# An eight-core transformer layer: an earlier scatter issue, an earlier transform burst, and a last down pass by output tile

**Profiler page.** How to read it: one execution, slowest core, us unless ns; L and a number is a source line. 1 busy time by engine, 2 the same in 40 slices (tenths; PEclk the granted TensorE clock), 3 DMA queues, 4 the chain that set the end, 5 groups by cost and what they waited for, 6 DMA issues and landing times.

```text
span 1987.0 us, 24880 instructions; the slowest of 8 cores (1984.0 to 1987.0 us)
## 1 busy us (share of the span) xinstructions
PE 1920.2 (97%) x9948; PEld 881.1 (44%) x9948; DVE 496.6 (25%) x715; ACT 299.4 (15%) x493; POOL 135.8 (7%) x248
## 2 busy tenths in 40 slices
PE   5679999999999999999999999999997999999999
PEld 5544444444444444444444444444443334444444
DVE  7993604000552111111111111111112331000000
ACT  5752030011001111111111111111111220000000
POOL 4000000001000000000000000000001010010100
PEclk9889999999999999999999999999998999999999
DMA  9930009542956999999999999999979366491940
GB/s 160 158 47 1 1 10 166 115 81 45 232 170 84 102 91 80 100 102 93 81 97 102 95 80 97 102 97 90 85 73 150 44 113 141 93 162 43 155 100 22
DMA packets 87007, 191.48 MB, mean 96 GB/s; under 512 B 24304, under 2 KB 41712, under 8 KB 84208
## 3 DMA queue, kind: packets, MB, share of 16 engines
q0 software_dynamic: 47424, 134.23, 46.5%
q1 hardware_dynamic: 34224, 46.74, 25.4%
q10 hardware_dynamic: 5248, 8.92, 1.8%
HBM read 286.33 MB, written 16.78 MB: 153 GB/s over the span
## 4 chain that ended last, share of the span: by engine, by line
PE 92%; DVE 4%; DMA 2%; issue 1%; POOL 0%; ACTq 0%; ACT 0%; DVEq 0%; POOLq 0%
PE pp L865 22%; PE pp L828 22%; PE pp L837 22%; PE pp L757 8%; PE pp L801 6%; PE pp L786 6%; PE pp L747 3%; DVE bn L463 3%; DMA arena<-xT 2%; PE pp L848 1%; PE pp L814 1%; DMA arena<-arena 1%; PE pp L678 1%; DVE mx L476 1%; PE pp L655 0%
## 5 line engine op out<-in xcount | busy, mean ns | idle before, releaser
L837 PE MATMUL pp<-arena 128*128 128x512 bf16 x2048 | 463.2, 379 | 0.0
L828 PE MATMUL pp<-arena 128*128 128x512 bf16 x2048 | 462.9, 379 | 0.0
L865 PE MATMUL pp<-arena 128*128 128x512 bf16 x2048 | 449.5, 380 | 0.0
L865 PEld LDWEIGHTS pp<-arena 128*128 128x128 bf16 x2048 | 198.1, 98 | 249.2 <-issue 16.1
L828 PEld LDWEIGHTS pp<-arena 128*128 128x128 bf16 x2048 | 200.4, 98 | 241.6
L837 PEld LDWEIGHTS pp<-arena 128*128 128x128 bf16 x2048 | 197.9, 98 | 247.0 <-issue 12.8
L579 DVE TENSOR_TENSOR arena<-arena,pp 128x512 bf16<-128x512 bf16 x128 | 87.9, 687 | 607.7 <-PE pp L837 607.7
L398 ACT ACTIVATE arena<-pp 128x512 bf16<-128x512 f32 x128 | 76.4, 597 | 785.9 <-PE pp L828 785.9
L757 PE MATMUL pp<-arena 128*128 128x512 bf16 x768 | 167.8, 379 | 0.0
L757 PEld LDWEIGHTS pp<-arena 128*128 128x128 bf16 x768 | 74.4, 98 | 91.7 <-issue 3.4
L801 PE MATMUL pp<-arena 128*128 128x512 bf16 x512 | 110.7, 379 | 0.0
(11 more groups left out here) (82 smaller groups left out, 915.6 us busy)
## 6 DMA issues: line engine op xcount, KB each, us to landing
arena<-w1H POOLq DMA_DIRECT2D x64, 512.0 KB, 8.9
arena<-w3H POOLq DMA_DIRECT2D x64, 512.0 KB, 8.0
arena<-w2H POOLq DMA_DIRECT2D x64, 512.0 KB, 7.2
arena<-xT POOLq DMA_DIRECT2D x32, 512.0 KB, 51.5
arena<-arena SPq DMA_DIRECT2D x120, 128.0 KB, 12.5
arena<-wvH POOLq DMA_DIRECT2D x16, 512.0 KB, 6.3
arena<-woH POOLq DMA_DIRECT2D x4, 2048.0 KB, 25.0
arena<-xT SPq DMA_DIRECT2D x8, 1024.0 KB, 7.3
```

The lines of the kernel that those rows point to most:

```text
L828: mm = e.matmul(bank[u % 2], w1_sb[a % 4][:, c, :], y2[:, c, tt * 512:(tt + 1) * 512], start=(c == 0), stop=(c == 15))
L837: mm = e.matmul(bank[2 + u % 2], w3_sb[a % 4][:, c, :], y2[:, c, tt * 512:(tt + 1) * 512], start=(c == 0), stop=(c == 15))
L865: mm = e.matmul(bank[4 * (p % 2) + tc], hp[:, b, (4 * tg + tc) * 128:(4 * tg + tc + 1) * 128], w2_sb[q % 16][:, b % 4, :], start=(b == 0), ...
```

**Starting point.**

| what | before |
|---|---|
| median of 3 runs | 1988.14 us (1987.9 to 1988.67) |
| profiled execution, its time | 1988.6 us |
| its span on the slowest core | 1987.0 us (cores: 1984.0 to 1987.0) |
| TensorE busy | 1920.2 us, 97% of the span |
| VectorE, ScalarE, GpSimd busy | 25%, 15%, 7% |
| chain that ended last | TensorE 92%, VectorE 4%, DMA 2% |
| L865, down product: 2048 matmuls of 128x512 | 449.5 us, mean 380 ns of one |
| L865, its 2048 weight loads of 128x128 | 198.1 us, mean 98 ns of one |
| granted clock of TensorE, 1470 to 1505 us | 1.00 |
| granted clock, 1505 to 1513.6 us; 1513.6 to 1525 us | 0.69; 0.64 |
| granted clock, 1530 to 1600 us | 1.00 |

**Reference program.**

```python
x = x + attention(layernorm(x), Wq, Wk, Wv, Wo)      # x: (2, 4096, 2048) f32

def ffn(x, W1, W2, W3):
    up_gate = jnp.einsum('bsd,hd->bsh', x, W1)       # W1, W3: (8192, 2048)
    up_lin = jnp.einsum('bsd,hd->bsh', x, W3)
    hidden = jax.nn.silu(up_gate) * up_lin
    hidden = fwht(hidden)                            # along the 8192 features, / sqrt(8192)
    return jnp.einsum('bsh,dh->bsd', hidden, W2)     # W2: (2048, 8192)

x = x + ffn(layernorm(x), W1, W2, W3)
```

**Patch.** ScalarE calls `scatter_upper(0)` after the Silu of unit 124 instead of that of unit 126. TensorE runs `burst(0)` after 11 of the 16 matmuls of the last W3 group (unit 127) instead of after that group, with the same three waits ahead of it; VectorE evicts this burst ahead of its product for unit 127 instead of after it. The last down pass (tokens 512 to 1023, columns 1536 to 2047) runs its four token tiles one after the other, 64 blocks each, instead of all four in each block; its fourth tile is done as two halves of 256 columns in two PSUM banks, each with its own residual and its own store, the last one issued by SyncE. `burst` and `residual` are as before, and the moved lines of VectorE's `h2_evict` are left out below.

```diff
@@ SyncE
-            for k in range(4):
+            e.wait_ge(s_x3, 33)
+            e.dma_start(out=out[896:1024, 1792:2048], in_=x3[3][:, 256:512]).then_inc(s_out[3], 16)
+            for k in range(3):
                 e.wait_ge(s_out[k], 16 * 8)
+            e.wait_ge(s_out[3], 16 * 9)
@@ ScalarE
                 if u % 4 == 0:
                     lo_copy(u // 4 - 1)
-                if u == 126:
+                if u == 124:
                     scatter_upper(0)
...
-            for n in range(32):
+            for n in range(31):
...
                 e.dma_start(out=out[tch * 128:(tch + 1) * 128, ob * 512:(ob + 1) * 512],
                             in_=x3[n % 4]).then_inc(s_out[n % 4], 16)
+            e.wait_ge(s_x3, 32)
+            e.dma_start(out=out[896:1024, 1536:1792], in_=x3[3][:, 0:256]).then_inc(s_out[3], 16)
@@ VectorE
+            for u in range(128):
+                if u == 127:
+                    h2_evict(0)
+                e.wait_ge(s_silu, u + 1)
+                e.wait_ge(s_lm, u + 1)
+                e.tensor_tensor(sg[u % 6], sg[u % 6], bank[2 + u % 2], ALU.mult).then_inc(s_hid, 1)
+                if u % 4 == 3 and u < 127:
+                    combine(u // 4)
...
-            for i in range(4):
+            for i in range(1, 4):
                 h2_evict(i)
...
-            for n in range(4, 32):
+            for n in range(4, 31):
                 residual(n)
+            e.wait_ge(s_x2l[3], 16 * 8)
+            for h in range(2):
+                xv = x3[3][:, 256 * h:256 * h + 256]
+                e.wait_ge(s_dn, 32 + h)
+                e.tensor_tensor(xv, xv, bank[7 - 4 * h][:, 0:256], ALU.add).then_inc(s_x3, 1)
@@ TensorE
                 for c in range(16):
+                    if u == 127 and c == 11:
+                        e.wait_ge(s_sc, 64 * 30)
+                        e.wait_ge(s_sct[0], 128)
+                        e.wait_ge(s_h1e, 124)
+                        burst(0)
                     mm = e.matmul(bank[2 + u % 2], w3_sb[a % 4][:, c, :], y2[:, c, tt * 512:(tt + 1) * 512],
                                   start=(c == 0), stop=(c == 15))
                 mm.then_inc(s_lm, 1)
...
-            e.wait_ge(s_sc, 64 * 30)
-            e.wait_ge(s_sct[0], 128)
-            e.wait_ge(s_h1e, 124)
-            burst(0)
             e.wait_ge(s_h2e, 2)
             e.wait_ge(s_h2d, 2)
             burst(1)
...
-            for p in range(2, 8):
+            def down_tile(tc, b, dst, cols):
+                return e.matmul(dst, hp[:, b, (4 + tc) * 128:(5 + tc) * 128],
+                                w2_sb[b // 4][:, b % 4, cols], start=(b == 0), stop=(b == 63))
+
+            for p in range(2, 7):
                 for b in range(64):
                     down(p, b)
+            for tc in range(3):
+                e.wait_ge(s_x3, 21 + tc)
+                for b in range(64):
+                    mm = down_tile(tc, b, bank[4 + tc], slice(0, 512))
+                mm.then_inc(s_dn, 1)
+            e.wait_ge(s_x3, 28)
+            for h in range(2):
+                for b in range(64):
+                    mm = down_tile(3, b, bank[7 - 4 * h][:, 0:256], slice(256 * h, 256 * h + 256))
+                mm.then_inc(s_dn, 1)
```

More of the change, by code:

```diff
@@ L574, in combine @@
                     e.tensor_tensor(h1s[1][:, cols], lo_f[j], bank_b, ALU.subtract).then_inc(s_h1e, 1)
[L576 to L581, removed]
             def h2_evict(i):
@@ L817, in had, with burst @@
                     e.matmul(bank_b[hi, :], h64p[hi, 64:128], y[hi, :], start=True, stop=True).then_inc(s_h, 1)
+            def burst(i):
+                for j in range(2):
+                    t = 2 * i + j
+                    k = t % 32
+                    cols = slice((i // 16) * 512, (i // 16) * 512 + 512)
+                    bank_a = bank[burst_base(i) + 2 * j]
+                    bank_b = bank[burst_base(i) + 2 * j + 1]
+                    lo, hi = slice(0, 64), slice(64, 128)
+                    e.matmul(bank_a[lo, :], h64p[lo, 0:64], hp[lo, 2 * k, cols],
+                             start=True, stop=True).then_inc(s_h64, 1)
+                    e.matmul(bank_b[lo, :], h64p[hi, 64:128], hp[hi, 2 * k + 1, cols],
+                             start=True, stop=True).then_inc(s_h64, 1)
+                    e.matmul(bank_a[hi, :], h64p[lo, 0:64], hp[lo, 2 * k + 1, cols],
+                             start=True, stop=True).then_inc(s_h64, 1)
+                    e.matmul(bank_b[hi, :], h64p[hi, 64:128], hp[hi, 2 * k, cols],
+                             start=True, stop=True).then_inc(s_h64, 1)
             for u in range(128):
@@ L839, in pe_program @@
                 mm.then_inc(s_lm, 1)
[L840 to L855, removed]
             def down(p, b):
```

**Predicted.** TensorE was taken to bound the kernel (97% busy), standing still for one transfer. Savings of 10.0 + 2 + 1.8 - 0.3 = 13.5 us gave a forecast of 1974.8 us, between 1972.5 and 1979.5.

**Outcome.** Change in run time: -0.71%.

The changed kernel took 1973.99 us (median, 1973.83 to 1974.8) against 1988.41 us before: 14.4 us less, a ratio of 0.9929 with a 95% interval of 0.9917 to 0.9941.

A forecast was written before the change was run, and what follows sets the result against it.

The forecast's parts named there:

- The issue releases the burst: Ahead of the second transform's first burst: ScalarE's scatter share, issued about 1484.1 to 1487.8, lands before the burst at 1503.6.
- The margin: Before the first burst: with 15.5 us to land, the scatter arrives at 1503.4, just ahead of the burst at 1503.6.
- the forecast was 10.0: Start of the down product: near 1506.9 instead of 1516.88, 10.0 us sooner.
- The clock, 2 us forecast: First eight down matmuls and the burst after them: without idle time the clock stays up, some 2 us more saved.
- The end, 1.8 us forecast: After TensorE's last matmul: one half-width residual and one half-size store, an estimated 2.8 us instead of 4.65, 1.8 us off.
- The half-width matmuls, 0.3 us forecast against: Last down pass: the half-width matmuls cost a few tenths, 0.3 us in the sum.
- The strongest case for a slower kernel: Scatter still lands at 1513, weight loads stand bare before 128 half-width matmuls (12.5 us more): about 1998 us; chance 0.02.
- the loss that I had forecast: Burst moved alone: five matmuls behind the wait run at the slow clock, first down matmul 0.9 us later: 1989 us.

**Why the prediction was right.**

It forecast 1974.8 us, and the kernel took 1973.99. (Its terms, 13.5 us off the 1988.14 us of the kernel before, come to 1974.6.) The main cause of the 14.4 us is the moment at which ScalarE issued its half of the last scatter: with that issue moved two units ahead and nothing else, the kernel took 1977.88 instead of 1988.00 us, 10.1 us less.

**The issue releases the burst.** The prediction said that TensorE's 8.76 us of standing still ahead of the first burst belong to a transfer that was issued at 1494.73 us though its data were there at 1484.06, and that an issue at 1484.1 lands in time for a burst inside the last group. It held. ScalarE issued at 1484.63 us in the profiled core, the last packets moved before 1501, and the burst began at 1504.27 without a wait. The margin was larger than forecast. The forecast let 15.5 us pass from the end of the four issues, which left 0.2 us to spare; but the 15.52 us in the chain before began with the last issue (1497.86), and from the end of the issues (1498.46) to the landing it was 14.9 us. After the change the last packets had moved at most 13.1 us after the issues (1487.93 to 1501), and over 3 us were to spare. The first down matmul came 10.3 us sooner within its stage; the forecast was 10.0. Most of the rest is that the stretch from the burst to that matmul took 2.86 us, where the forecast kept the 3.25 us of the kernel before, which ran at the lower clock.

**The burst's place is a second step, worth 1 us.** With the early issue alone, the first down matmul came 6.31 us after the start of the last group; with the burst inside the group as well, 5.33 us, since five matmuls then cover the eviction (1.58 us bare without them); on every core the stage up to the last first-half transform took 13.64 or 13.65 us instead of 14.65 or 14.66. Moved alone, with the late issue kept, the burst only took the wait along into the group (9.42 us of it), and the kernel took 1986.64 and 1987.63 us, which is not clear of the 1987.30 to 1988.75 us of the kernel before.

**The clock, 2 us forecast.** The prediction took the matmuls behind the wait, 0.45 us each against 0.217 us later, for slow by the clock that fell in the wait. The granted clock was 0.50 between the landing and the first down matmul before, and 1.00 after. From the first down matmul to the last first-half transform the stage took 10.66 us before and 8.32 us after, 2.3 us less. Filling the same wait with 36 matmuls that nobody reads, with the transfer as late as ever, brought 2.7 us by itself (1985.31 against 1988.00 us), with the granted clock at 1.00 and the eight matmuls at 1.90 us instead of 3.59. The Trainium skill, on the page "TensorE: Matmul & The Clock Gate", section "Part 1: The HAM clock gate (the "warmup" mystery)", says that a busy array runs at 2.4 GHz and an idle one is let through at half of that; the trace agrees, with matmuls 0.45 us apart behind the wait and 0.216 us apart where TensorE had been busy.

**The end, 1.8 us forecast.** From TensorE's last matmul to the end the span held 4.65 us before, with four residuals of 512 columns in 2.48 us and four stores, and 2.78 us after, with one residual of 256 columns in 0.42 us and one store. That is 1.9 us. With the last pass alone changed, the kernel took 1985.69 us, 2.3 us less; the half microsecond between the two is less than the 2 us by which the stage around the wait, unchanged in that run, differs from core to core.

**The half-width matmuls, 0.3 us forecast against.** They cost 0.1 us: the two halves came 13.91 us apart in sum, a full tile 13.81 us. The weight loads, 98 ns each, stayed hidden behind matmuls 108 ns apart (6.92 us over 64). The strongest case for a slower kernel had been that those loads would stand bare, for 12.5 us, and that the scatter would land no sooner than before; neither was seen. The same page of the Trainium skill, section "Back-to-back issue gap", gives N / 2.4 + 2.5 ns between isolated matmuls at the upper clock, by which 256 columns take 109 ns; the trace agrees with that figure, though here a weight load stands between the matmuls.

The sum by the traces is 10.3 + 2.3 + 1.9 - 0.1 = 14.4 us. That it meets the difference of the medians to a tenth is luck: the two profiled spans are 13.8 us apart, because the changed kernel reached its last W3 group 0.55 us later, and the core profiled before had the longest of the eight stages around the wait (26.29 us from the last W3 group to the last first-half transform; the mean was 25.4 us). The three parts tried alone gave 10.1, about 1 and 2.3 us; whether they are worth more together than apart can't be told from these runs.

**What to carry to other kernels.**

When the engine that sets the time waits for a transfer, look at when each of its pieces was issued and when its data were ready: two queues that share one scatter should issue at the same point, and a piece put behind unrelated work on one of them delays the whole (here 10 us). Look for something to place between a small step and its eviction only once the wait ahead of it is gone. Where a wait can't be removed, what follows it may also run at the lower clock, and the last output tile should be small, for the work behind the last matmul is bare.

**What the runs showed of the hardware.**

- Standing still for 8.76 us cost TensorE more than that time: the four bursts and 32 down matmuls that came next took 12.51 to 13.91 us, by core, with the lower clock at their start, against 10.91 us at the upper one throughout, and 36 matmuls whose results nobody reads brought 2.7 us back (1985.31 against 1988.00 us).
- The lower clock weighs on whatever comes first after the wait. With five matmuls of the old group behind it, these took 0.46 us each, and the down product after them ran at full speed on the profiled core (seven matmuls in 1.67 us), so that moving work behind the wait did not bring the loss that I had forecast (1989 us; 1986.64 and 1987.63 measured).
- Both halves of the scatter issued in the same 4 us took no longer to land than when issued 10 us apart: 12.4 us at the median from issue to landing for ScalarE's half, 13.4 us before; 10.9 us for SyncE's, 11.7 us before.
- The wait for the late transfer made the cores differ by 2.1 us in this stage (24.17 to 26.29 us); without it all eight took the same time to 0.01 us (13.64 or 13.65 us).
